# Order of the indirect transfers of an edge stage: four gathers, then four scatters, or one of each in turn

## The chip, the cores and the metric

The kernel runs on one core of a Trainium2 chip. The metric is the device time of one execution, in microseconds (us). A core has a matmul engine (PE, with its weight loads as PEld), a vector engine (DVE), a scalar engine (ACT), GpSimd (POOL) and a queue for plain transfers (SP). Here POOL issues all transfers whose rows are picked by an index (indirect transfers). 16 DMA engines move the bytes.

## The reference

A graph has 6250 nodes with 128 features and 100,000 edges, sorted by target node. The first layer gives each edge a two-layer network with batch norm and sums the results by target. The second layer is attention over each edge in both directions. Cut to that layer:

```
src_vec = concat([x[node_i], stf]);  tgt_vec = concat([x[node_j], ef, et])
q = relu(src_vec @ Wq + bq);  k = relu(tgt_vec @ Wk + bk);  v = tgt_vec @ Wv + bv
att = sum(q * k, per head) * SCALE
e = exp(att - segment_max(att, node_i)[node_i])
msg = e / segment_sum(e, node_i)[node_i] * v
out_emb = segment_sum(msg, node_i)
h = relu(concat([out_emb, x]) @ W1 + b1);  out = layernorm(x + h @ W2 + b2)
```

## The kernel before

The program is a series of stages with a barrier between them. The change lies in `l1_edges_ordered`, the edge stage of the second layer (names that begin with edgeso in the profile). The stage before it, `l1_nodes`, wrote a table `tn` in HBM with one row of 386 floats per node: its share of q, k and v, and where its messages begin. The stage after it, `l1_softmax`, reads the messages back by node.

The edges are cut into 196 groups of 512 (GROUPS), each of them four chunks of 128 (CG). A ring of four buffers (R) holds the groups in flight, and a loop of 49 iterations (T) has four turns, p = 0 to 3, one for each group n. For one group:

- SP loads the source indices `idx`, the edge features `ft` and `fe`, the target row numbers, and `win`, the table rows of the 128 nodes in which all targets of the group lie.
- POOL gathers the table rows of the 512 source nodes into `rows`, with four indirect transfers (L1569), one per chunk. Each adds to the semaphore `got`.
- PE multiplies the edge features with their weights (L1611, L1613). DVE adds the gathered rows (L1650, L1652) and works out the slots `to` of the messages (L1654). Only then PE adds the target rows with a one-hot matmul, in `join` (L1600).
- ACT applies relu and copies the value part of the source messages (L1676, L1681), then adds to `tv_ok`, for which PE waits before it reuses that PSUM buffer.
- DVE, in `finish`, multiplies q with k (L1629, one instruction with two operands in SBUF) and reduces to one score per head (L1632), which raises `msg_ok`. It does so for group n-1 after the additions of group n.
- ACT stores the target messages as one plain transfer. POOL scatters the source messages, four indirect transfers (L1576), one per chunk, three groups late (AH = 3): in turn n it scatters group n-3.

The order of the work on POOL is the order of the code. A turn is: wait for `idx_in`, four gathers, wait for `msg_ok` of group n-3, four scatters. The first three turns have no scatters, and after the last turn the scatters of three groups follow. `hold` is a wait with a small counter increment behind it. DVE and ACT wait for `put`, the landing of the scatters of group n-4, before they overwrite its message buffer. POOL waits for nothing else in the stage until its end.

Of the kernel before, what the change touches and what calls it, by code (L numbers as in the profile page):

```python
# [12 lines left out]
CG = 4  # L13
# [27 lines left out]
def turns(eng, count, body):  # L41

    body(0)
    if count > 1:
        with eng.Fori(1, count) as i:
            body(i)


def first(i):
    return isinstance(i, int) and i == 0  # L50
# [13 lines left out]
def hold(eng, sem, value, passed):  # L64

    eng.wait_ge(sem, value)
    eng.sem_inc(passed, 1)
# [1429 lines left out]
def l1_edges_ordered(nc, d, m):  # L1497
# [7 lines left out]
    R, AH = 4, 3  # L1505
    with ctx:
        wt, we = sb("wt", [DE, D]), sb("we", [P, 2 * D])
        idx = [sb(f"idx{p}", [P, CG], i32) for p in range(R)]
# [5 lines left out]
        rows = [sb(f"rows{p}", [P, CG, TN_W]) for p in range(R)]  # L1514
# [3 lines left out]
        msg = [[sb(f"msg{w}{p}", [P, CG, MSG_W]) for p in range(R)] for w in range(2)]  # L1518
        to = [sb(f"to{p}", [P, CG], i32) for p in range(R)]
# [6 lines left out]
        idx_in, f_in, t_in, got, put, stored = (  # L1526
            [sem(f"{x}{p}") for p in range(R)] for x in ("idx_in", "f_in", "t_in", "got", "put", "stored"))
        GOT = CG * 16
        T = GROUPS // R
        with nc.Block() as block:  # L1530
            @block.sync
            def _(sp):
                sp.dma_start(wt[:, :], d.wt).then_inc(w_in, 16)
                sp.dma_start(we[:, :], d.we).then_inc(w_in, 16)
                sp.wait_ge(zero_ok, 1)
                for w in range(2):
                    sp.dma_start(d.msg_of[w][EP:EP + SLOTS, :], zero[:, :]).then_inc(zero_out, 16)

                def body(i):
                    for p in range(R):  # L1540
                        n = i * R + p + 1
                        if not first(i):
                            sp.wait_ge(got[p], i * GOT)
                        sp.dma_start(idx[p][:, :], d.idx[ds(n - 1, 1), :, 0:CG].rearrange("a p c -> (a p) c")
                                     ).then_inc(idx_in[p], 16)
                        if not first(i):
                            sp.wait_ge(picked, n - R)
                        sp.dma_start(target[p][:, :],
                                     d.rowf[1, 0, ds(i * (R * GE) + p * GE, GE)].partition_broadcast(P)
                                     ).then_inc(t_in[p], 16)  # L1550
                        if not first(i):
                            hold(sp, mm, n - R, passed_sp)
                        sp.dma_start(ft[p][:, :], d.ft[:, ds(i * (R * GE) + p * GE, GE)]).then_inc(f_in[p], 16)
                        sp.dma_start(fe[p][:, :], d.fe[:, ds(i * (R * GE) + p * GE, GE)]).then_inc(f_in[p], 16)
                        if not first(i):
                            hold(sp, joined, n - R, passed_sp)
                        base = sp.value_load(m.bases[0:1, ds(n - 1, 1)], min_val=0, max_val=N)
                        sp.dma_start(win[p][:, :], d.tn[ds(base, P), 0:3 * D]).then_inc(f_in[p], 16)
                turns(sp, T, body)
                sp.wait_ge(zero_out, 32)  # L1560

            @block.gpsimd
            def _(g):
                def gather(i, p, n):


                    hold(g, idx_in[p], i * 16 + 16, passed)
                    for c in range(CG):
                        g.indirect_dma_start(rows[p][:, c, :], None, d.tn, bass.IndirectOffsetOnAxis(  # L1569
                            ap=idx[p][:, c:c + 1], axis=0)).then_inc(got[p], 16)  # L1570

                def scatter(p, n):

                    hold(g, msg_ok, n * 2, passed)
                    for c in range(CG):
                        g.indirect_dma_start(d.msg_of[0], bass.IndirectOffsetOnAxis(  # L1576
                            ap=to[p][:, c:c + 1], axis=0), msg[0][p][:, c, :], None).then_inc(put[p], 16)

                def body(i):
                    for p in range(R):  # L1580
                        n = i * R + p + 1
                        gather(i, p, n)
                        if not (first(i) and p < AH):
                            scatter((p - AH) % R, n - AH)
                turns(g, T, body)
                for n in range(GROUPS - AH, GROUPS):
                    scatter(n % R, n + 1)
                for p in range(R):
                    g.wait_ge(put[p], GOT * T)

# [587 lines left out]
```

## Time and profile before

| What | Value |
|---|---|
| Median of 3 runs | 4861.05 us (4855.33 to 4864.29) |
| Profiled execution, its own time | 4850.47 us |
| Its span, first to last instruction | 4848.5 us |
| Stretch of the changed stage | 1897 to 3993 us, 2096 us |
| POOL busy in that stretch | 1610.41 us, 1568 instructions |
| PE busy in that stretch | 1735.25 us, granted clock 0.79 |
| DMA share in that stretch | 0.68, 191 GB/s |

The stretch begins with the first gather and ends with the last scatter. The other stages take 1897 us ahead of it and 855 us behind it. A POOL instruction of the kind DMA_INDIRECT is the work of issuing one indirect transfer; its bytes land later. Between two of them the trace shows 0.30 us of idle time with the releaser "issue", which means that POOL waited for nothing that the profile shows. A wait that did hold POOL up has a semaphore's source as its releaser.

### The profile page before, as it was taken

The page shows a single profiled execution, that of the slowest core. Times are in us where ns is not written, and L with a number is a line of the kernel's source. Part 1 is how long each engine was busy: PE and PEld are TensorE (multiplying, and loading weights), DVE is VectorE, ACT ScalarE, POOL GpSimd, SP SyncE. Part 2 cuts the span into 40 slices and gives each one's busy share as a digit, 9 for nine tenths or more (in the row PEclk, how much of TensorE's full clock was granted, in tenths as well). Part 3 has the DMA queues.
Part 4 walks back from the last instruction along what each step waited for, and adds up shares of the span by engine and source line. Part 5 has one row for each costly group of instructions (what it writes and reads, how often), then busy time and mean ns, then how long its engine had stood idle before and what let it go on. Part 6 is the DMA issues. An engine that isn't in the chain of part 4 may idle for free. (4 is left out here: it accounts for less than half of the span.)

```text
span 4848.5 us, 73018 instructions
## 1 busy us (share of the span) xinstructions
PE 3981.5 (82%) x15135; PEld 2460.3 (51%) x15135; DVE 3078.5 (63%) x8016; ACT 1391.1 (29%) x2533; POOL 2855.9 (59%) x2801
## 2 busy tenths in 40 slices
PE   5777777787899955888888888888888868999995
PEld 3566565663499943444444444444444433443443
DVE  4777777776767765444444444444444448999996
ACT  1666666666544411111111111111111110000001
POOL 2777777770011124777777777777777774454440
PEclk8777878778999976877787778777778779999997
DMA  6777777777544434666666666666666658887883
GB/s 163 191 190 190 193 189 191 192 189 262 198 124 131 131 100 143 192 193 191 189 196 196 187 196 194 191 193 191 190 196 193 194 151 314 294 298 275 296 298 92
DMA packets 553042, 954.55 MB, mean 197 GB/s; under 512 B 133953, under 2 KB 337954, under 8 KB 526626
## 3 DMA queue, kind: packets, MB, share of 16 engines
q0 software_dynamic: 130016, 478.05, 32.5%
q1 hardware_dynamic: 344514, 361.28, 27.1%
q10 hardware_dynamic: 78464, 114.72, 6.7%
q14 instruction: 36, 0.29, 0.0%
q8 instruction: 12, 0.20, 0.0%
HBM read 774.17 MB, written 179.55 MB: 197 GB/s over the span
## 5 line engine op out<-in xcount | busy, mean ns | idle before, releaser
L649 POOL DMA_INDIRECT firsto_gs<-ta,firsto_idx x784 | 774.7, 988 | 309.0 <-issue 220.7
L1569 POOL DMA_INDIRECT edgeso_rows<-tn,edgeso_idx x784 | 811.0, 1034 | 247.3 <-issue 239.0
L1576 POOL DMA_INDIRECT msg_s<-edgeso_msg,edgeso_to x784 | 799.5, 1020 | 246.3 <-issue 238.3
L1611 PE MATMUL edgeso_ps<-edgeso_wt,edgeso_ft 64*128 64x128 f32 x1568 | 464.0, 384 | 360.3 <-ACT edgeso_msg L1681 340.4
L1845 PE MATMUL soft_ps<-soft_prod,ident 128*128 128x512 f32 x1600 | 713.0, 600 | 49.6 <-DVE soft_prod L1818 47.7
L1613 PE MATMUL edgeso_ps<-edgeso_we,edgeso_fe 128*128 128x256 f32 x1568 | 727.6, 555 | 0.0
L1676 ACT ACTIVATE edgeso_ftr<-edgeso_ps 128x512 f32<-128x512 f32 x392 | 212.8, 595 | 1786.2 <-PE edgeso_ps L1600 1786.2
L1650 DVE TENSOR_TENSOR edgeso_fs<-edgeso_ps,edgeso_rows 128x1024 f32<-128x1024 f32 x196 | 240.1, 1225 | 749.4 <-DMA edgeso_rows<-tn,edgeso_idx 593.7
L1600 PE MATMUL edgeso_ps<-edgeso_win,edgeso_pick 128*128 128x384 f32 x1568 | 676.7, 585 | 3.9 <-DVE edgeso_msg L1652 3.9
L1611 PEld LDWEIGHTS edgeso_ps<-edgeso_wt,edgeso_ft 64*128 64x128 f32 x1568 | 288.2, 229 | 749.1 <-issue 639.6
L1845 PEld LDWEIGHTS soft_ps<-soft_prod,ident 128*128 128x128 f32 x1600 | 298.7, 191 | 463.7 <-issue 343.3
L1600 PEld LDWEIGHTS edgeso_ps<-edgeso_win,edgeso_pick 128*128 128x128 f32 x1568 | 384.2, 245 | 254.6 <-issue 130.8
L1818 DVE TENSOR_TENSOR soft_prod<-soft_run,soft_w 128x2048 f32<-128x2048 f32 x200 | 449.6, 2290 | 1.3 <-ACT soft_w L1859 0.8
L689 PEld LDWEIGHTS firsto_ps<-ident,firsto_gs 128*128 128x128 f32 x1568 | 261.6, 246 | 364.3 <-DMA firsto_gs<-ta,firsto_idx 329.2
L689 PE MATMUL firsto_ps<-ident,firsto_gs 128*128 128x128 f32 x1568 | 287.7, 342 | 187.1 <-DMA firsto_gs<-ta,firsto_idx 186.8
L1629 DVE SCALAR_TENSOR_TENSOR edgeso_prod<-edgeso_fs,edgeso_ftr 128x1024 f32<-128x1024 f32 x196 | 240.0, 1225 | 314.6 <-ACT edgeso_msg L1681 314.4
L1613 PEld LDWEIGHTS edgeso_ps<-edgeso_we,edgeso_fe 128*128 128x128 f32 x1568 | 298.3, 238 | 125.1 <-issue 66.3
L1870 POOL DMA_INDIRECT soft_run<-msg_s,soft_at x103 | 96.6, 938 | 361.1 <-DVE soft_at L1742 360.1
L684 PE MATMUL firsto_ps<-firsto_pick,firsto_win 128*128 128x512 f32 x392 | 277.6, 797 | 0.4 <-ACT firsto_pick L706 0.4
L1870 POOL DMA_INDIRECT soft_run<-msg_t,soft_at x103 | 253.8, 2464 | 33.2 <-issue 32.9
L1006 POOL TENSOR_TENSOR thirdo_sums<-thirdo_sums,thirdo_part 128x64 f32 x196 | 60.0, 306 | 344.3 <-ACT thirdo_part L1046 327.2
L1632 DVE TENSOR_REDUCE edgeso_msg<-edgeso_prod 128x8 f32<-128x512 f32 x392 | 250.6, 681 | 6.7
(230 smaller groups left out, 5822.0 us busy)
## 6 DMA issues: line engine op xcount, KB each, us to landing
msg_t<-edgeso_msg ACTq DMA_DIRECT2D x196, 260.0 KB, 2.2
firsto_keyrow<-rowf SPq DMA_DIRECT2D x196, 256.0 KB
h<-firsto_h ACTq DMA_DIRECT2D x196, 256.0 KB
second_h<-h SPq DMA_DIRECT2D x98, 512.0 KB, 4.7
thirdo_h<-h SPq DMA_DIRECT2D x196, 256.0 KB, 2.7
edgeso_fe<-in_fe SPq DMA_DIRECT2D x196, 256.0 KB
edgeso_win<-tn SPq DMA_DIRECT2D x196, 192.0 KB
firsto_target<-rowf SPq DMA_DIRECT2D x196, 128.0 KB
```

What stands on the lines that cost most here:

```text
L649: g.indirect_dma_start(gs[k][:, c, :], None, d.ta, bass.IndirectOffsetOnAxis(ap=idx[k][:, c:c + 1], axis=0)).then_inc(got[k], 16)
L684: nc.tensor.matmul(ps[p][:, :], win[k][:, :], pick[p][:, :], start=True, stop=False, skip_group_check=True)
L689: last = nc.tensor.matmul(ps[p][:, c * P:(c + 1) * P], gs[k][:, c, :], m.ident[:, :], start=False, stop=True, skip_group_check=True)
L1569: g.indirect_dma_start(rows[p][:, c, :], None, d.tn, bass.IndirectOffsetOnAxis(ap=idx[p][:, c:c + 1], axis=0)).then_inc(got[p], 16)
L1576: g.indirect_dma_start(d.msg_of[0], bass.IndirectOffsetOnAxis(ap=to[p][:, c:c + 1], axis=0), msg[0][p][:, c, :], None).then_inc(put[p], 16)
L1600: last = nc.tensor.matmul(ps[p % 2][:, c, 0:3 * D], pick[p][:, c * P:(c + 1) * P], win[p][:, :], start=False, stop=True, skip_group_check= ...
L1611: nc.tensor.matmul(ps[p % 2][:, c, 0:D], ft[p][:, c * P:(c + 1) * P], wt[:, :], start=True, stop=False, skip_group_check=True)
L1613: last = nc.tensor.matmul(ps[p % 2][:, c, D:3 * D], fe[p][:, c * P:(c + 1) * P], we[:, :], start=False, stop=False, skip_group_check=True)
L1632: nc.vector.tensor_reduce(msg[w][p][:, :, D:MSG_W], prod[:, :, w * D:(w + 1) * D].rearrange("p c (h f) -> p c h f", h=HEADS), X, ALU.add). ...
L1818: nc.vector.tensor_tensor(prod[k % 2][:, half, :].rearrange("p s (h f) -> p s h f", h=HEADS), slots[:, half, 0:D].rearrange("p s (h f) -> ...
L1845: last = nc.tensor.matmul(ps[p], m.ident[:, :], prod[k % 2][:, c * TOP_UP:(c + 1) * TOP_UP, :], start=c == 0, stop=c == steps - 1)
L1870: g.indirect_dma_start(run[p][:, x, :, :].rearrange("p s f -> p (s f)"), None, flat, bass.IndirectOffsetOnAxis(ap=at[p][:, x:x + 1], axis= ...
```

## The change

`gather` and `scatter` now issue one chunk each. The waits stand in the turn's body. A turn is: wait for `idx_in`, gather chunk 0, wait for `msg_ok` of group n-3, and then scatter chunk c, gather chunk c+1, for c from 0 to 3 (the last one has no gather). The number of transfers, their sizes and their buffers stay as they are. The first three turns still have gathers alone, and the last three groups' scatters still stand in a row at the end.

```diff
--- before.py
+++ after.py
@@ -1561,30 +1561,32 @@
 
             @block.gpsimd
             def _(g):
-                def gather(i, p, n):
-
-
-                    hold(g, idx_in[p], i * 16 + 16, passed)
-                    for c in range(CG):
-                        g.indirect_dma_start(rows[p][:, c, :], None, d.tn, bass.IndirectOffsetOnAxis(
-                            ap=idx[p][:, c:c + 1], axis=0)).then_inc(got[p], 16)
-
-                def scatter(p, n):
-
-                    hold(g, msg_ok, n * 2, passed)
-                    for c in range(CG):
-                        g.indirect_dma_start(d.msg_of[0], bass.IndirectOffsetOnAxis(
-                            ap=to[p][:, c:c + 1], axis=0), msg[0][p][:, c, :], None).then_inc(put[p], 16)
+                def gather(p, c):
+                    g.indirect_dma_start(rows[p][:, c, :], None, d.tn, bass.IndirectOffsetOnAxis(
+                        ap=idx[p][:, c:c + 1], axis=0)).then_inc(got[p], 16)
+
+                def scatter(p, c):
+                    g.indirect_dma_start(d.msg_of[0], bass.IndirectOffsetOnAxis(
+                        ap=to[p][:, c:c + 1], axis=0), msg[0][p][:, c, :], None).then_inc(put[p], 16)
 
                 def body(i):
                     for p in range(R):
                         n = i * R + p + 1
-                        gather(i, p, n)
-                        if not (first(i) and p < AH):
-                            scatter((p - AH) % R, n - AH)
+                        behind = not (first(i) and p < AH)
+                        hold(g, idx_in[p], i * 16 + 16, passed)
+                        gather(p, 0)
+                        if behind:
+                            hold(g, msg_ok, (n - AH) * 2, passed)
+                        for c in range(CG):
+                            if behind:
+                                scatter((p - AH) % R, c)
+                            if c + 1 < CG:
+                                gather(p, c + 1)
                 turns(g, T, body)
                 for n in range(GROUPS - AH, GROUPS):
-                    scatter(n % R, n + 1)
+                    hold(g, msg_ok, (n + 1) * 2, passed)
+                    for c in range(CG):
+                        scatter(n % R, c)
                 for p in range(R):
                     g.wait_ge(put[p], GOT * T)
```

The order of POOL's instructions at the start of the stage, before (the number behind `rows` and `idx` is the ring's buffer; `msg_s` is the table of source messages in HBM):

```order
L1569 DMA edgeso_rows0<-tn,edgeso_idx0 128x386 x4
L1569 DMA edgeso_rows1<-tn,edgeso_idx1 128x386 x4
L1569 DMA edgeso_rows2<-tn,edgeso_idx2 128x386 x4
L1569 DMA edgeso_rows3<-tn,edgeso_idx3 128x386 x4
L1576 DMA msg_s<-edgeso_msg00,edgeso_to0 100368x130 x4
```

And now:

```order
L1565 DMA edgeso_rows0<-tn,edgeso_idx0 128x386 x4
L1565 DMA edgeso_rows1<-tn,edgeso_idx1 128x386 x4
L1565 DMA edgeso_rows2<-tn,edgeso_idx2 128x386 x4
L1565 DMA edgeso_rows3<-tn,edgeso_idx3 128x386
L1569 DMA msg_s<-edgeso_msg00,edgeso_to0 100368x130
L1565 DMA edgeso_rows3<-tn,edgeso_idx3 128x386
L1569 DMA msg_s<-edgeso_msg00,edgeso_to0 100368x130
L1565 DMA edgeso_rows3<-tn,edgeso_idx3 128x386
```

The gathers of the first three turns stay in one row. In the fourth turn, the first with scatters, three of its four gathers have moved behind the wait for the first group's messages.

Two turns of the loop on POOL, before (L66 is a counter's arithmetic in the wait):

```order
L1569 DMA edgeso_rows0<-tn,edgeso_idx0 128x386 x4
L66 ISA
L1576 DMA msg_s<-edgeso_msg01,edgeso_to1 100368x130 x4
L1569 DMA edgeso_rows1<-tn,edgeso_idx1 128x386 x4
L66 ISA
L1576 DMA msg_s<-edgeso_msg02,edgeso_to2 100368x130 x4
```

And now:

```order
L1565 DMA edgeso_rows0<-tn,edgeso_idx0 128x386
L66 ISA
L1569 DMA msg_s<-edgeso_msg01,edgeso_to1 100368x130
L1565 DMA edgeso_rows0<-tn,edgeso_idx0 128x386
L1569 DMA msg_s<-edgeso_msg01,edgeso_to1 100368x130
L1565 DMA edgeso_rows0<-tn,edgeso_idx0 128x386
L1569 DMA msg_s<-edgeso_msg01,edgeso_to1 100368x130
L1565 DMA edgeso_rows0<-tn,edgeso_idx0 128x386
L1569 DMA msg_s<-edgeso_msg01,edgeso_to1 100368x130
L1565 DMA edgeso_rows1<-tn,edgeso_idx1 128x386
L66 ISA
L1569 DMA msg_s<-edgeso_msg02,edgeso_to2 100368x130
```

Every indirect transfer now follows one of the other kind. The turn's first scatter and its wait stand three places earlier, and its last gather three places later.

## Rows read from the trace of the kernel before

**Rows 1.** Busy time by stretch: from:to, length; PE, PEld, DVE, ACT, POOL; clock, DMA, GB/s

```profile
1897.00:3993.00 2096.00, 1735.25 (x4704) 970.73 (x4704) 953.75 (x1372) 309.13 (x588) 1610.41 (x1568) 0.79 0.68 191
```

**Rows 2.** Page, costliest groups: two POOL lines; busy, mean ns, idle before, releaser

```profile
L1569 POOL DMA_INDIRECT edgeso_rows<-tn,edgeso_idx x784 | 811.0, 1034 | 247.3 <-issue 239.0
L1576 POOL DMA_INDIRECT msg_s<-edgeso_msg,edgeso_to x784 | 799.5, 1020 | 246.3 <-issue 238.3
```

**Rows 3.** Waits from 1895 to 3996 us: waiter, releaser, total us, times, longest

```profile
DVE edgeso_fs L1650 <- DMA edgeso_rows<-tn,edgeso_idx: 593.7, 136, 7.6
...
PE edgeso_ps L1611 <- ACT edgeso_msg L1681: 340.4, 194, 1.8
...
POOL msg_s L1576 <- DVE edgeso_msg L1632: 7.7, 1, 7.7
```

**Rows 4.** Timeline of POOL, one turn: start, us, engine, line, operation, idle before

```profile
3020.94 0.99 POOL L1569 DMA_INDIRECT edgeso_rows<-tn,edgeso_idx  x1 [0.30 <-issue]
3022.23 0.96 POOL L1569 DMA_INDIRECT edgeso_rows<-tn,edgeso_idx  x1 [0.30 <-issue]
3023.50 0.95 POOL L1569 DMA_INDIRECT edgeso_rows<-tn,edgeso_idx  x1 [0.30 <-issue]
...
3026.00 1.00 POOL L1576 DMA_INDIRECT msg_s<-edgeso_msg,edgeso_to  x1 [0.30 <-issue]
3027.30 0.98 POOL L1576 DMA_INDIRECT msg_s<-edgeso_msg,edgeso_to  x1 [0.31 <-issue]
```

**Rows 5.** Groups of instructions, the same turn (3020.9 to 3031.1): count, busy, mean ns

```profile
L1576 POOL DMA_INDIRECT msg_s<-edgeso_msg,edgeso_to x4 | 3.9, 980 | 1.2 <-issue 1.2
L1569 POOL DMA_INDIRECT edgeso_rows<-tn,edgeso_idx x4 | 3.8, 961 | 1.2 <-issue 1.2
```

**Rows 6.** Groups, that turn's first gather and its first scatter alone

```profile
L1569 POOL DMA_INDIRECT edgeso_rows<-tn,edgeso_idx x1 | 1.0, 988 | 0.3 <-issue 0.3
L1576 POOL DMA_INDIRECT msg_s<-edgeso_msg,edgeso_to x1 | 1.0, 998 | 0.3 <-issue 0.3
```

**Rows 7.** Groups, gathers with no scatters between (1909 to 1917), and scatters alone (3984 to 3993)

```profile
L1569 POOL DMA_INDIRECT edgeso_rows<-tn,edgeso_idx x7 | 6.6, 947 | 2.1 <-issue 2.1
L1576 POOL DMA_INDIRECT msg_s<-edgeso_msg,edgeso_to x8 | 7.8, 969 | 2.4 <-issue 2.1 <-DMA msg_s<-edgeso_msg,edgeso_to 0.3
```

**Rows 8.** Timeline of all engines near 3000 us: DVE and POOL

```profile
3000.76 1.23 DVE L1629 SCALAR_TENSOR_TENSOR edgeso_prod<-edgeso_fs,edgeso_ftr 128x1024 f32<-128x1024 f32 x1 [1.04 <-ACT edgeso_msg L1681]
3000.82 2.00 POOL L1569 DMA_INDIRECT edgeso_rows<-tn,edgeso_idx  x1 [0.30 <-issue]
```

**Rows 9.** One line, L1650 of DVE from 2000 to 2400 us, and what it waited for

```profile
L1650 DVE TENSOR_TENSOR edgeso_fs<-edgeso_ps,edgeso_rows x37: 1224/1225/1225, 2010.6 to 2391.9; 128x1024 f32<-128x1024 f32 x37
...
  PE edgeso_ps L1613: 75.2, 32
```

**Rows 10.** Timeline of POOL, start of the stage

```profile
1916.79 0.95 POOL L1569 DMA_INDIRECT edgeso_rows<-tn,edgeso_idx  x1 [0.30 <-issue]
...
1925.48 1.01 POOL L1576 DMA_INDIRECT msg_s<-edgeso_msg,edgeso_to  x1 [7.74 <-DVE edgeso_msg L1632]
```

**Rows 11.** Timeline of all engines, 3002 to 3016 us: one reduction, one scatter

```profile
3002.01 1.28 DVE L1632 TENSOR_REDUCE edgeso_msg<-edgeso_prod 128x8 f32<-128x512 f32 x2
...
3015.81 1.00 POOL L1576 DMA_INDIRECT msg_s<-edgeso_msg,edgeso_to  x1 [0.30 <-issue]
```

**Rows 12.** Timeline of all engines, 3971 to 3989 us, the end of the stage

```profile
3971.30 0.95 POOL L1569 DMA_INDIRECT edgeso_rows<-tn,edgeso_idx  x1 [0.30 <-issue]
...
3975.17 1.22 DVE L1650 TENSOR_TENSOR edgeso_fs<-edgeso_ps,edgeso_rows 128x1024 f32<-128x1024 f32 x1 [5.62 <-DMA edgeso_rows<-tn,edgeso_idx]
...
3984.46 1.28 DVE L1632 TENSOR_REDUCE edgeso_msg<-edgeso_prod 128x8 f32<-128x512 f32 x2
...
3988.27 0.97 POOL L1576 DMA_INDIRECT msg_s<-edgeso_msg,edgeso_to  x1 [0.30 <-issue]
```

## Prediction

> **What bounds the kernel now.** I read the stage table first: the changed stage takes 2096 us, with PE busy for 1735, POOL for 1610 and DMA at a share of 0.68 [rows 1]. By busy time PE looks like the bound. The waits say otherwise. POOL issues 1568 transfers there, 811.0 + 799.5 = 1610.5 us busy, and its idle time but for some 16 us is 239.0 + 238.3 us of "issue" [rows 2], 0.305 us ahead of each instruction. 1610.5 + 477.3 = 2088 of 2096 us. Its one wait for messages is 7.7 us long and comes once in 196 groups, while DVE waits 136 times for gathered rows [rows 3]. So POOL runs back to back from the fourth turn to the end, and nothing but the time that its own instructions take can lengthen or shorten the stage while that lasts. The DMA engines don't hold it up: of its idle time only 8.3 us at the very start, for the first indices (247.3 less 239.0 us in [rows 2]), end with a transfer's landing.
>
> PE is close behind. It idles only for ACT's `tv_ok`, 340.4 us in 194 waits [rows 3], which is its own loop and not the gathers. Early in the stage DVE's L1650 comes every (2391.9 - 2010.6) / 36 = 10.59 us and waits for PE in 32 of 37 cases [rows 9]. That is PE's cadence when POOL doesn't hold it. Keep that number as the floor of a turn.
>
> **What a turn of POOL costs.** The reader should look at the durations in order [rows 4]. The first gather takes 0.99 us, the second 0.96, the third 0.95; then the first scatter 1.00, the second 0.98. The pattern repeats in every undisturbed turn. Is it the switch from one kind of transfer to the other, or the wait that stands ahead of the first? At the start and the end of the stage there are waits at every fourth transfer too, but no switches: seven gathers average 947 ns and eight scatters 969 ns [rows 7]. So it is the switch. Four and four in a row take 4 x 0.961 + 4 x 0.980 = 7.76 us [rows 5]. Add 8 x 0.305 = 2.44 us of gaps.
>
> The rest is stalls. 193 turns of 7.764 us, twelve gathers of 0.947 and twelve scatters of 0.969 make 1521.4 us; POOL was busy for 1610.5. The 89 us between, 0.46 us a turn, come in single long instructions: at 3000.82 a gather takes 2.00 us, and it began 0.06 us after DVE's L1629, which ran until 3001.99 [rows 8]. Its remaining 0.83 us begin where L1629 ends. A transfer that starts inside L1629 waits for its end, 1.04 us at worst (2.00 - 0.96); one that is already under way isn't touched. With 1.23 us of L1629 against a slot of 1.27 us, some transfer nearly always starts inside, and where it does is a matter of phase. A turn is thus 7.76 + 2.44 + 0.46 = 10.66 us, just above PE's 10.59.
>
> The Trainium skill has a rule for this ("SBUF — State Buffer", section "Who interferes with whom"): a DVE instruction with two SBUF inputs contends with a GpSimd instruction that reads SBUF, and the one that comes second blocks fully. By that rule the trace agrees on POOL's side, where the 2.00 us row shows the block. The rule speaks against any order that puts transfers at the start of L1629; it gives the second rival below.
>
> **The change part by part.**
>
> Switches. Every transfer in turns 4 to 196 now follows one of the other kind. Each takes what the first of its kind takes now, 0.988 and 0.998 us [rows 6]: 4 x 0.988 + 4 x 0.998 = 7.94 us, 0.18 more than 7.76. In 193 turns that is +34.7 us. No turn of before has a kind that lasts for one transfer only, so this has to be bounded. Below: the price might need several of one kind to build up, and be nothing: 0. Above: the second transfer of a run still pays about 0.014 us (0.96 against 0.947), so a switch that never settles could pay that on top, 8 x 0.014 x 193 = 22 us more. I take the first-of-kind durations, as they are the nearest rows.
>
> Gaps. 1568 of them stay; the counter's arithmetic moves with its wait and hides in them as now. 0.
>
> Start. The first scatter waits for the first group's messages until 1925.48; the gathers of the fourth turn, the last at 1916.79, lie ahead of that wait [rows 10]. Now three of them stand behind it. They lose their cover: 3 x (0.95 + 0.305) = +3.8 us. POOL's whole train is that much later, and nothing gives it back, since POOL doesn't wait again. Should PE be the bound at that time, it is nothing.
>
> The wait for messages in the loop. It stands three slots earlier in its turn, 3 x 1.30 = 3.9 us, and behind it are now queued three gathers of the next group, for which DVE and then PE wait. In the early turns it stays where it was in time, since the start's 3.8 us moved everything on POOL. Later DVE follows the landing of the last gather, which is issued three slots later; so DVE's reduction comes 3.9 us later as well. The reduction that a scatter at 3015.81 needs ended at 3003.29 [rows 11]: 12.5 us to spare, 12.5 - 3.9 - 3.9 = 4.7 us left. I charge nothing. If single groups eat it up, PE's lateness is what POOL pays, up to some 10 us in all, as PE's cadence is shorter than POOL's new turn and catches up.
>
> The scatters' landing, for which DVE and ACT wait. The last scatter of a turn ends where it did, and the next use of the buffer comes after gathers that are now later. 0.
>
> The stalls. The number of L1629 stays 196. How they fall is a phase between DVE and POOL that I can't follow. I take today's mean, 0.46 us a turn, 0 change. Bounds: 0 and 1.04 us a turn.
>
> Transfers. The same bytes through the same queue, more evenly mixed with the scatters. A gather may land sooner. POOL waits for none of it: 0.
>
> End. The last gather ends at 3972.25, DVE adds its rows at 3975.17, and its scores are there at 3985.74, 13.5 us after the gather; the last group's scatters begin at 3988.27 [rows 12]. Now only nine scatters lie between, 9 x (0.969 + 0.305) + 0.3 = 11.8 us. A wait of 13.5 - 11.8 = +1.7 us appears.
>
> Sum: 34.7 + 3.8 + 1.7 = +40.2 us. On the profiled execution, 4850.5 us, that is 4890.7. It lies 10.6 us below the median of the runs, 4861.05, to which the same sum gives 4901. A turn should go from 10.66 to 10.84 us, and PE's floor of 10.59 lies below both.
>
> **The rivals.**
>
> No price for the switch (chance 0.14). If a run of one kind only gets faster after three or four transfers for another reason, single ones in turn cost 0.96 or less. For it: no row shows alternation. Against it: the drop comes at once with the second transfer, and the rise at once with the first of the other kind. Then only start and end are left, +5.5 us: 4867.
>
> The phase locks badly (0.16). Once DVE follows the landing of each gather, L1629 comes at a fixed distance from POOL's slots, and POOL's slots begin anew after each stall. For it: DVE waits for a gather's landing 136 times [rows 3], and more often if POOL is slower. Against it: PE takes unequal times, since its granted clock moves (0.79 is a mean of two levels), and DVE waits for it too. At 1.0 us a turn instead of 0.46 it costs 0.54 x 193 = 104 us on top: 4901 + 104 = 5005. It lies on the slow side as well.
>
> The phase falls well (0.09): faster, or as fast. L1629 begins just behind the start of a slot and ends before the next. The stall goes to about 0, and the turn to 7.94 + 2.44 = 10.38 us; from a stall of 0.21 us down, PE's 10.59 takes over. Then 193 x (10.59 - 10.66) = -13.5 us, and with PE as the bound the 3.8 us of the start go too: -13.5 + 1.7 = -12: 4849. For it: the slots are now all alike, 1.29 to 1.30 us, so that a lock can last. Against it: L1629 nearly fills a slot, so that this phase is narrow.
>
> The new wait bites (0.05): the 4.7 us don't last, and POOL is tied to PE's and ACT's loop from then on. One more wait of 0.2 us a turn would be 39 us: 4940.
>
> **How the numbers follow.** The forecast has 0.56: 4901 us, its own range 4882 to 4928 (the second-of-kind price above, half of the switch price below). The range that is to hold 8 of 10 reaches down to take in the case without a price, and up through partly locked stalls (0.4 us a turn more): 4857 to 4982. A measurement of this kernel tells a difference from no change from about 0.2%, 10 us. Faster by more than that is most of the case of the good phase, 0.08. Within it lie the case without a price and its neighbours, 0.16. Slower: 0.76.
>
> **What would show it.** In the trace after, undisturbed gathers of the loop take 0.99 and scatters 1.00 us, each of them, and the three first turns still 0.95. If single ones read 0.95 to 0.97, the switch has no price. POOL's busy time in the stage should rise from 1610 to about 1645 us, its idle time stay at 0.30 us a gap, with one wait of about 11 us at the first scatter and one of 1 to 3 us at the last group's. PE's idle time would grow, with waits of its `join` or of DVE for gathers. The stalls are read off as POOL's busy time less the sum of undisturbed ones: 89 us now; every 0.1 us a turn moves the time by 19 us. The forecast is wrong if that sum moves by more than 25 us, or if L1569's waits for DVE's messages recur within the loop.

## The result and the profile after

The changed kernel takes 4882.0 us (median of 8 runs, 4873.4 to 4890.8); the kernel before, beside it, 4866.1 us (8 runs, 4855.3 to 4869.5). The ratio is 1.0035 with a 95% interval of 1.0023 to 1.0046: slower by 16 to 17 us, where 40 were forecast. Direction, place and bound are as forecast; the size is less than half, and nearer to the 5.5 us of the rival without a price than to the forecast. The profiled execution took 4882.4 us, 32 us more than that of before, but 5 us of it lie ahead of the changed stage, and the profiled execution of before was a quick one of its kind (experiment 1).

The page's two lines of POOL, which answer to [rows 2]:

```profile
L1565 POOL DMA_INDIRECT edgeso_rows<-tn,edgeso_idx x784 | 828.0, 1056 | 248.0 <-issue 238.3
...
L1569 POOL DMA_INDIRECT msg_s<-edgeso_msg,edgeso_to x784 | 802.3, 1023 | 253.1 <-issue 238.0
```

Busy time is 828.0 + 802.3 = 1630.3 us, 19.8 more than before, and a gap is still 0.305 us. The median, smallest and largest duration of each kind, in ns:

```profile
L1565 POOL DMA_INDIRECT edgeso_rows<-tn,edgeso_idx x784: 945/973/2030, 1902.5 to 4004.6; - x196
```

```profile
L1569 POOL DMA_INDIRECT msg_s<-edgeso_msg,edgeso_to x784: 964/990/2001, 1931.2 to 4024.6; - x196
```

An undisturbed gather takes 0.973 us and an undisturbed scatter 0.990. The forecast had 0.988 and 0.998. Some 3 ns of that belong to this execution and not to the change: the gathers of the first layer (L649), which the change doesn't touch, are 3 ns longer in it too. Before first, then after:

```profile
L649 POOL DMA_INDIRECT firsto_gs<-ta,firsto_idx x784: 940/944/1453, 88.5 to 1100.4; - x196
```

```profile
L649 POOL DMA_INDIRECT firsto_gs<-ta,firsto_idx x784: 940/947/1472, 89.4 to 1101.2; - x196
```

POOL's timeline in the loop, to set beside [rows 4]; the columns are start, duration, engine, line, operation, idle before:

```profile
2999.72 0.97 POOL L1565 DMA_INDIRECT edgeso_rows<-tn,edgeso_idx  x1 [0.31 <-issue]
3001.00 0.99 POOL L1569 DMA_INDIRECT msg_s<-edgeso_msg,edgeso_to  x1 [0.30 <-issue]
3002.29 0.97 POOL L1565 DMA_INDIRECT edgeso_rows<-tn,edgeso_idx  x1 [0.30 <-issue]
3003.57 0.99 POOL L1569 DMA_INDIRECT msg_s<-edgeso_msg,edgeso_to  x1 [0.30 <-issue]
3004.86 1.94 POOL L1565 DMA_INDIRECT edgeso_rows<-tn,edgeso_idx  x1 [0.30 <-issue]
3007.11 0.99 POOL L1569 DMA_INDIRECT msg_s<-edgeso_msg,edgeso_to  x1 [0.30 <-issue]
```

The drop within a run is gone, since there are no runs, and each transfer sits between the first of a run (0.99, 1.00) and the last (0.95, 0.97). The fifth row is a stall, as in [rows 8]. DVE's two long instructions around it, from the timeline of all engines:

```profile
3002.93 1.23 DVE L1652 TENSOR_TENSOR edgeso_fs<-edgeso_ps,edgeso_rows 128x1024 f32<-128x1024 f32 x1 [4.93 <-DMA edgeso_rows<-tn,edgeso_idx]
3004.74 1.22 DVE L1631 SCALAR_TENSOR_TENSOR edgeso_prod<-edgeso_fs,edgeso_ftr 128x1024 f32<-128x1024 f32 x1
```

The scatter at 3003.57 begins inside the addition L1652, which is as long but reads one operand from PSUM, and takes its 0.99 us. The gather at 3004.86 begins inside the product (L1631 here, L1629 in before), which reads both from SBUF, and takes 1.94. The stalls in all: busy time less undisturbed time is 1630.3 - 193 x (4 x 0.973 + 4 x 0.990) - 23.0 = 91.9 us of stalls, against 89 before. (The 23.0 us are the twelve gathers and twelve scatters without a partner, as in the prediction.)

The waits in the stage, which answer to [rows 3]:

```profile
DVE edgeso_fs L1652 <- DMA edgeso_rows<-tn,edgeso_idx: 1025.9, 190, 7.5
...
PE edgeso_ps L1613 <- ACT edgeso_msg L1683: 340.3, 194, 1.8
...
PE edgeso_ps L1602 <- DVE edgeso_msg L1654: 70.9, 55, 6.8
...
POOL msg_s L1569 <- DVE edgeso_msg L1634: 15.0, 3, 11.2
```

DVE now waits for gathers in 190 groups instead of 136. PE still waits 340 us for ACT, its own loop, and besides 71 us for DVE's additions, a wait that the trace of before shows once, at 3.9 us: PE has become the follower. Its granted clock over the stage, the third figure from the end:

```profile
1897.00:4032.00 2135.00, 1695.78 (x4704) 934.13 (x4704) 943.10 (x1373) 309.00 (x588) 1630.29 (x1568) 0.82 0.66 188
```

That is 0.82 against 0.79 in [rows 1], with 40 us less of PE's busy time, and the stage is longer all the same. Start and end of the stage on POOL:

```profile
1919.05 0.95 POOL L1565 DMA_INDIRECT edgeso_rows<-tn,edgeso_idx  x1 [0.30 <-issue]
1931.20 1.01 POOL L1569 DMA_INDIRECT msg_s<-edgeso_msg,edgeso_to  x1 [11.20 <-DVE edgeso_msg L1634]
```

```profile
4004.59 0.97 POOL L1565 DMA_INDIRECT edgeso_rows<-tn,edgeso_idx  x1 [0.30 <-issue]
...
4013.43 0.96 POOL L1569 DMA_INDIRECT msg_s<-edgeso_msg,edgeso_to  x1 [1.27 <-DVE edgeso_msg L1634]
...
4020.78 0.97 POOL L1569 DMA_INDIRECT msg_s<-edgeso_msg,edgeso_to  x1 [2.55 <-DVE edgeso_msg L1634]
```

The first scatter's wait is 11.20 us instead of 7.74. At the end there are two new waits, 1.27 and 2.55 us, where one of 1.7 was forecast.

### The profile page after: what moved, and what is told of

Its sections match the earlier page's. It is cut to its first block and busy times, and to the rows that moved or that the text cites. A ratio compares the mean times of both kernels' runs of the same rounds, so it can differ in the third digit from the quotient of the medians.

```text
span 4880.5 us, 73018 instructions
## 1 busy us (share of the span) xinstructions
PE 3965.7 (81%) x15135; PEld 2438.9 (50%) x15135; DVE 3067.1 (63%) x8016; ACT 1391.7 (29%) x2533; POOL 2873.4 (59%) x2801
## 5 line engine op out<-in xcount | busy, mean ns | idle before, releaser
L1565 POOL DMA_INDIRECT edgeso_rows<-tn,edgeso_idx x784 | 828.0, 1056 | 248.0 <-issue 238.3
L649 POOL DMA_INDIRECT firsto_gs<-ta,firsto_idx x784 | 774.0, 987 | 309.8 <-issue 221.9
L1569 POOL DMA_INDIRECT msg_s<-edgeso_msg,edgeso_to x784 | 802.3, 1023 | 253.1 <-issue 238.0
L1652 DVE TENSOR_TENSOR edgeso_fs<-edgeso_ps,edgeso_rows 128x1024 f32<-128x1024 f32 x196 | 240.0, 1224 | 1054.1 <-DMA edgeso_rows<-tn,edgeso_idx 1025.9
L1602 PE MATMUL edgeso_ps<-edgeso_win,edgeso_pick 128*128 128x384 f32 x1568 | 657.8, 571 | 71.6 <-DVE edgeso_msg L1654 70.9
L1615 PE MATMUL edgeso_ps<-edgeso_we,edgeso_fe 128*128 128x256 f32 x1568 | 704.2, 539 | 0.0
L1602 PEld LDWEIGHTS edgeso_ps<-edgeso_win,edgeso_pick 128*128 128x128 f32 x1568 | 362.1, 235 | 330.4 <-issue 202.8
L684 PE MATMUL firsto_ps<-firsto_pick,firsto_win 128*128 128x512 f32 x392 | 288.1, 825 | 0.2 <-ACT firsto_pick L706 0.2
L1631 DVE SCALAR_TENSOR_TENSOR edgeso_prod<-edgeso_fs,edgeso_ftr 128x1024 f32<-128x1024 f32 x196 | 239.1, 1220 | 49.2 <-ACT edgeso_msg L1683 49.2
```

The source lines that it names most:

```text
L649: g.indirect_dma_start(gs[k][:, c, :], None, d.ta, bass.IndirectOffsetOnAxis(ap=idx[k][:, c:c + 1], axis=0)).then_inc(got[k], 16)
L684: nc.tensor.matmul(ps[p][:, :], win[k][:, :], pick[p][:, :], start=True, stop=False, skip_group_check=True)
L1602: last = nc.tensor.matmul(ps[p % 2][:, c, 0:3 * D], pick[p][:, c * P:(c + 1) * P], win[p][:, :], start=False, stop=True, skip_group_check= ...
L1615: last = nc.tensor.matmul(ps[p % 2][:, c, D:3 * D], fe[p][:, c * P:(c + 1) * P], we[:, :], start=False, stop=False, skip_group_check=True)
```

## The experiments

The theory after the result: POOL's own issue time sets the stage, and the change costs what the switches cost there, 18 us, with a few more at the ends. Rivals: the gathers that land later cost in the loop; the moved wait costs; the stalls of POOL behind L1629 shifted; or the two first profiles aren't comparable. In the table, the stage's length is from the first gather's start to the last scatter's end, and stalls are worked out as above, with each order's own undisturbed durations. The fences with the edits tell them in short and are not the code itself; those of experiments 2, 3, 4, 7 and 8 stand against the order of before.

| Kernel | Stage, us | POOL busy | of it stalls | Ratio to before (95%) |
|---|---|---|---|---|
| before | 2095.8 | 1610.5 | 89 | |
| 1 before again | 2105.7 | 1615.9 | 95 | 1.0002 (0.9993 to 1.0012) |
| after | 2123.0 | 1630.3 | 92 | 1.0035 (1.0023 to 1.0046) |
| 9 after again | 2130.5 | 1636.0 | 102 | 1.0036 (1.0022 to 1.0049) |
| 2 pairs | 2117.6 | 1628.8 | 90 | 1.0036 (1.0023 to 1.0050) |
| 3 rotated | 2091.8 | 1601.6 | 80 | 0.9991 (0.9981 to 1.0001) |
| 4 eights | 2107.2 | 1617.3 | 102 | 1.0003 (0.9994 to 1.0012) |
| 5 no product, old order | 2090.1 | 1530.2 | 9 | 0.9986 (0.9977 to 0.9995) |
| 6 no product, new order | 2089.9 | 1543.4 | 9 | 0.9980 (0.9971 to 0.9990) |
| 7 wait early | 2101.4 | 1612.1 | 91 | 1.0001 (0.9991 to 1.0010) |
| 8 one and three | 2107.8 | 1618.4 | 85 | 1.0026 (1.0017 to 1.0035) |
| 10 one SBUF operand, split | 2010.1 | 1526.1 | 5 | 0.9804 (0.9791 to 0.9818) |
| 11 the same, new order | 2032.7 | 1544.0 | 9 | 0.9844 (0.9830 to 0.9857) |
| 12 one SBUF operand | 2682.0 | 1533.5 | 12 | 1.1180 (1.1163 to 1.1197) |

### 1 and 9: the same two kernels again

No edit.

> The kernel before, once more, for a second profile of it. Theory A (the change's cost on POOL is the switches, and stalls stay as they were): POOL's busy time in the stage is within 10 us of 1610, of which stalls 80 to 100 us, and the ratio is 1.000. Theory B (the stalls are a matter of phase and vary by tens of us from run to run, so that the first profiles of before and after can't be subtracted): the stalls differ from 90 us by more than 15.

> The changed kernel once more, for a second profile of it. Theory A (the change's price is its switches, at 0.973 and 0.990 us a transfer, 18 us in the stage, and some 3 us at either end, less what before waits in its early turns): undisturbed durations as in the first profile, stalls 80 to 105 us, ratio 1.0025 to 1.0045. Theory B (the first profile's durations were that execution's own): the undisturbed durations differ by more than 3 ns.

Experiment 1 showed undisturbed durations as before and 95 us of stalls; its stage is 10 us longer than that of the first profile. Part of this is in a wait that the first profile had once, at 7.7 us:

```profile
POOL msg_s L1576 <- DVE edgeso_msg L1632: 12.3, 5, 7.1
```

It now comes five times, 12.3 us in all: 7.1 us for the first scatter, and four waits of 1.3 us in the early turns, each some 1.0 us over the usual gap. So the old order can run into messages early on, where PE is behind; the first profile of before happened to slip by them. The median durations in experiment 9, in ns:

```profile
L1565 POOL DMA_INDIRECT edgeso_rows<-tn,edgeso_idx x784: 942/970/2026, 1896.2 to 4005.6; - x196
```

```profile
L1569 POOL DMA_INDIRECT msg_s<-edgeso_msg,edgeso_to x784: 963/987/2017, 1924.8 to 4025.8; - x196
```

Both are 3 ns less than in the first profile of after, just within theory A, and L649's median is 944 ns again, as in both profiles of before. So 0.970 and 0.987 are the durations to set against before's, and the switches cost 193 x (4 x 0.970 + 4 x 0.987 - 7.764) = 12.4 us; the first profile's 3 ns on 1568 transfers are 4.7 us that only look like switches. Experiment 9 has 102 us of stalls, and two early waits where the first profile of after had none. The stages differ by 7 to 10 us between executions of one kernel, and the two pairs of profiles give 27 and 25 us for the change, the medians 16 and 22.

### 2: pairs

```diff
-for c in range(CG): gather; for c in range(CG): scatter
+gather 0, gather 1, wait, scatter 0, scatter 1, gather 2, gather 3, scatter 2, scatter 3
```

> Two gathers, two scatters, in turn. Theory A (the price of a switch depends only on the place in the run: first of its kind +0.042/+0.027 us, second +0.014/+0.015): undisturbed gathers take 0.988 and 0.960, scatters 0.996 and 0.984, base 7.86 us a turn, +19 us in the stage, with some 2 us at the start and 2 at the end: ratio 1.004 to 1.005. Theory B (the price grows with how many of the other kind went before; after one it is 0.973/0.990): the first gather takes 0.975 to 0.985 after two scatters and the second 0.95, base 7.80 to 7.84, +8 to +15 us: ratio 1.002 to 1.0035.

POOL's timeline, two scatters and two gathers:

```profile
3005.14 1.00 POOL L1569 DMA_INDIRECT msg_s<-edgeso_msg,edgeso_to  x1 [0.30 <-issue]
3006.45 0.98 POOL L1569 DMA_INDIRECT msg_s<-edgeso_msg,edgeso_to  x1 [0.30 <-issue]
3007.73 0.99 POOL L1565 DMA_INDIRECT edgeso_rows<-tn,edgeso_idx  x1 [0.30 <-issue]
3009.03 0.97 POOL L1565 DMA_INDIRECT edgeso_rows<-tn,edgeso_idx  x1 [0.31 <-issue]
```

A pair shows the first two places of a run of four, 0.988 and 0.960, 0.996 and 0.984 in the medians: theory A in its durations. The ratio, 1.0036, is between the two ranges expected and the same as the changed kernel's. The base of a turn is 7.86 us with four switches in it. The changed kernel has eight, and its base is no longer: 7.83 us in experiment 9, 7.85 in the first profile. So a switch costs less than half as much where it is to a single transfer.

### 3: rotated

```diff
-four gathers, wait, four scatters
+three gathers, wait, four scatters, the fourth gather
```

> Three gathers, the wait, four scatters, the fourth gather: runs of four of a kind as in before, but the last gather of a group is issued as late as in the changed kernel. Theory A (POOL's own time sets the stage, late gathers cost nothing in the loop): base 7.76 us a turn as before, +1.3 us at the start, +3 us at the end: ratio 1.000 to 1.0015. Theory B (a late last gather costs in the loop, since DVE and PE follow it, or shifts where the stalls fall): stalls well above 90 us or waits of POOL for messages in the loop, ratio 1.003 or more.

Theory B falls. The last gather of each group is issued where the changed kernel has it, and nothing is lost: the ratio is 0.9991, a little below theory A's range, and its interval just includes 1. The page's lines of POOL:

```profile
L1569 POOL DMA_INDIRECT msg_s<-edgeso_msg,edgeso_to x784 | 840.5, 1072 | 250.4 <-issue 238.0
...
L1565 POOL DMA_INDIRECT edgeso_rows<-tn,edgeso_idx x784 | 761.1, 971 | 248.1 <-issue 238.4
```

840.5 + 761.1 = 1601.6 us, all undisturbed durations as in before. The stalls are 80 us, 9 fewer; whether that is this order's phase or this execution's can't be told from one profile. The late gather is ruled out as a cost of this size, and so is a rise of the stalls that comes with it.

### 4: eights

```diff
-per turn: four gathers, wait, four scatters
+per two turns: four gathers, wait, four gathers, four scatters, wait, four scatters
```

> Two turns merged: eight gathers, then eight scatters. Theory A (price by place in the run): half the switches, undisturbed gathers 0.988, 0.960, then six at 0.946, scatters 0.996, 0.984, six at 0.969; base 7.71 us a turn against 7.76, -10 us, of which PE's cadence of 10.59 us lets some -8 us through; start and end +5: ratio 0.998 to 1.001. Theory B (price by how many of the other kind went before): the first gather after eight scatters takes over 1.00 us, and nothing is won: ratio 1.000 to 1.002.

POOL's timeline around the switch from eight scatters to eight gathers:

```profile
3009.82 0.97 POOL L1569 DMA_INDIRECT msg_s<-edgeso_msg,edgeso_to  x1 [0.30 <-issue]
3011.09 0.99 POOL L1565 DMA_INDIRECT edgeso_rows<-tn,edgeso_idx  x1 [0.30 <-issue]
3012.39 0.96 POOL L1565 DMA_INDIRECT edgeso_rows<-tn,edgeso_idx  x1 [0.30 <-issue]
```

After eight scatters the first gather takes 0.99 us, as after four. Theory B's rise over 1.00 doesn't come: the price has its full size after two of the other kind. The base fell by 5 to 6 us in the stage, half of what theory A gave, as all durations were 3 ns up in this execution (L649 reads 947 ns here too), and the stalls, 102 us, took it back. No gain.

### 5 and 6: without the product

```diff
-step(v, scalar_tensor_tensor(prod, fs, 0.0, ftr, ALU.max, ALU.mult), prod_ok, n)
+step(v, memset(prod[:, 0, 0:1], 0.0), prod_ok, n)
-tensor_reduce(msg[w][p][:, :, D:MSG_W], prod[...])
+tensor_reduce(msg[w][p][:, :, D:MSG_W], fs[p % 2][...])
```

> The kernel before without the product L1629 (left out: the scores are reduced from the unmultiplied sums, so the output isn't the reference's); with it go the stalls and 1.2 us of DVE per group. Theory A (POOL's own time, stalls among it, sets the stage, with PE's loop right below): POOL's turn could be 7.76 + 2.44 = 10.20 us, PE takes over at some 10.6, POOL begins to wait for messages, the stage shrinks by 0 to 15 us: ratio 0.997 to 1.000. Theory B (PE had more room than the early cadence shows): the turn goes to 10.2 us, -89 us, ratio 0.982.

> The changed kernel without the product L1629 (left out in the same way, output not the reference's). POOL's turn could be 7.85 + 2.44 = 10.29 us. Theory A (the change costs only because POOL sets the pace): with PE at some 10.6 us a turn the 0.095 us of the switches are hidden, and this is within 5 us of e5. Theory B (the alternation costs something else, in the DMA queues or in late gathers): it stays 15 us or more above e5. Theory C (PE has room, POOL still sets the pace): 18 us above e5 too, but with turns near 10.3 us and no waits of POOL in the loop.

Of 89 us of stalls 9 are left without L1629, and by the trace 8 of these lie in transfers that begin inside DVE's one-hot instruction, which writes `pick`. DVE's additions in experiment 5, and what they waited for:

```profile
L1649 DVE TENSOR_TENSOR edgeso_fs<-edgeso_ps,edgeso_rows x180: 1223/1224/1226, 1998.8 to 3896.5; 128x1024 f32<-128x1024 f32 x180
...
  PE edgeso_ps L1613: 621.7, 180
```

```profile
POOL msg_s L1576 <- DVE edgeso_msg L1631: 68.8, 33, 3.4
```

One group each (3896.5 - 1998.8) / 179 = 10.60 us, every wait of DVE's addition for PE, and POOL waits for messages 33 times in this stretch. That is the floor of 10.59 us that the prediction read from the early turns, though DVE has 1.2 us less to do in a group. The same in experiment 6, with the new order:

```profile
L1651 DVE TENSOR_TENSOR edgeso_fs<-edgeso_ps,edgeso_rows x179: 1223/1225/1225, 2009.4 to 3899.8; 128x1024 f32<-128x1024 f32 x179
...
  PE edgeso_ps L1615: 516.6, 141
  DMA edgeso_rows<-tn,edgeso_idx: 126.6, 38
```

(3899.8 - 2009.4) / 178 = 10.62 us. POOL's undisturbed gathers and scatters take 0.971 and 0.987 us there, so the switches are paid, 13 us of busy time, but behind PE: the stages are 2090.1 and 2089.9 us, and both kernels end within 3 us of each other. Where POOL doesn't set the pace, the change costs nothing: together with experiment 3 this shows that its cost is POOL's issue time. It also shows how little room there was: 80 us of stalls taken out of before gave 7 us by the ratio.

### 7: the wait alone

```diff
-four gathers, wait, four scatters
+one gather, wait, three gathers, four scatters
```

> The order of before, four gathers and four scatters, with only the wait for messages moved behind the first gather. Theory A: no price for switches, undisturbed durations as before; the first scatter's wait grows from 7.7 to some 11.5 us, +3.8 us at the start, perhaps given back where before waits for messages in its early turns: ratio 1.000 to 1.001. Theory B (the wait's new place is what costs in the changed kernel): +15 us, ratio 1.003.

The wait for the first messages now holds up a gather:

```profile
POOL edgeso_rows L1565 <- DVE edgeso_msg L1635: 10.2, 1, 10.2
```

10.2 us instead of 7.7 or 7.1, and no wait recurs in the loop. The ratio is 1.0001. The moved wait costs 3 us at the start. Whether it saves waits of the early turns one profile can't tell, as the first profile of before had none either. Of the 16 us it is at most those 3.

### 8: one and three

```diff
-four gathers, wait, four scatters
+gather 0, wait, scatter 0, gathers 1 to 3, scatters 1 to 3
```

> Gather, scatter, three gathers, three scatters: four switches a turn, as in pairs, but with runs of one and three. Theory A (a transfer's time depends on the kinds of the last two): gathers 0.988, 0.973, 0.960, 0.946, scatters 0.990, 0.996, 0.984, 0.969; base 7.81 us a turn, +9 us against before: ratio 1.001 to 1.003. Theory B (a fixed price per switch, however it is spread, 0.098 us a pair of them): base 7.86 us as in pairs, ratio 1.003 to 1.005.

POOL's timeline, the last two of three scatters, then the next turn's single gather and single scatter, then gathers:

```profile
3005.41 0.98 POOL L1569 DMA_INDIRECT msg_s<-edgeso_msg,edgeso_to  x1 [0.30 <-issue]
3006.70 0.97 POOL L1569 DMA_INDIRECT msg_s<-edgeso_msg,edgeso_to  x1 [0.30 <-issue]
3007.98 0.99 POOL L1565 DMA_INDIRECT edgeso_rows<-tn,edgeso_idx  x1 [0.30 <-issue]
3009.28 0.98 POOL L1569 DMA_INDIRECT msg_s<-edgeso_msg,edgeso_to  x1 [0.30 <-issue]
3010.56 0.98 POOL L1565 DMA_INDIRECT edgeso_rows<-tn,edgeso_idx  x1 [0.30 <-issue]
3011.85 0.96 POOL L1565 DMA_INDIRECT edgeso_rows<-tn,edgeso_idx  x1 [0.30 <-issue]
```

The sum is theory A's: 3.88 us of gathers and 3.94 of scatters, a base of 7.82 us, +12 us in the stage, ratio 1.0026. Its single values are not: the gather behind a lone scatter took 0.984 us instead of 0.973, the lone scatter 0.982 instead of 0.990, so the kinds of the last two transfers don't settle a duration. Theory B, a fixed price per switch, falls too. What is shown is the order of cost: above eight transfers in long runs of their kind (4 x 0.946 + 4 x 0.969 = 7.66 us), a turn pays 0.10 us with one run of four of each kind, 0.16 with runs of one and three, 0.17 one by one (experiment 9; 0.19 in the first profile with its 3 ns) and 0.20 in pairs. The 0.16 and 0.17 are too near to be told apart. Why an issue takes longer behind one of the other kind, no run shows.

### 10, 11 and 12: a version that beats both

The stalls and PE's loop are each in the way of the other, as experiment 5 shows. Experiment 10 takes out both. ACT no longer copies q and k of the target side out of PSUM, but applies relu to DVE's sums in SBUF; DVE reads the other operand from PSUM; and reading, and so PE's wait for the buffer, goes in two halves of two chunks.

```diff
-ACT: ftr = relu(ps)            # two instructions, after joined
+ACT: fs = relu(fs)             # one instruction, after added
-DVE: prod = max(fs, 0) * ftr   # one instruction
+DVE: for each half, after ACT's copy of the half: prod = max(ps, 0) * fs  # two instructions
-PE: wait tv_ok (n - 2), then four chunks
+PE: wait prod_ok of the first half, two chunks, wait for the second half, two chunks
```

> The order of before. ACT applies relu to the sums in place, and DVE multiplies them with the other operand read from PSUM, in two halves of two chunks, so that no DVE instruction has two SBUF operands, and PE may start on the first two chunks of a buffer while the last two are still read. Theory A (stalls come from the two SBUF operands alone, and PE's floor from its wait for the whole buffer): POOL has no stalls, its turn is 7.76 + 2.44 = 10.20 us, PE waits less, -80 to -89 us: ratio 0.982 to 0.986. Theory B (PE's loop gets no shorter, as its clock falls with the idle time gone or DVE's product comes late): a turn of 10.5 us or more with waits of POOL for messages, ratio 0.994 or more.

> The same with the changed order, one gather and one scatter in turn. Theory A (POOL's own time sets the pace, without stalls, so the switches count in full and nothing of phase is left in it): POOL's base 7.85 us a turn, 18 us over e10, and 3 to 7 us more at start and end: ratio to e10 1.004 to 1.005. Theory B (PE sets the pace in both): within 5 us of e10.

> As e10, with the buffer read and freed as a whole. Theory A: no stalls of POOL here either, but PE waits for ACT's copy and then DVE's product, 0.6 + 1.4 us and two hand-overs, 0.3 us longer a group than in before; PE's loop of some 10.9 us sets the pace, POOL waits for messages: ratio 1.005 to 1.015. Theory B (PE isn't the bound even then): a turn of 10.2 us, ratio 0.984.

The page's lines of POOL in experiment 10, four and four:

```profile
L1578 POOL DMA_INDIRECT msg_s<-edgeso_msg,edgeso_to x784 | 771.0, 983 | 244.4 <-issue 230.7
L1571 POOL DMA_INDIRECT edgeso_rows<-tn,edgeso_idx x784 | 755.1, 963 | 247.9 <-issue 228.7
```

771.0 + 755.1 = 1526.1 us, 5 us over the undisturbed 1521.4. A turn is 10.2 us, the stage 86 us shorter than in the first profile of before (96 than in experiment 1), and the kernel takes 4763.7 us (median of 5), 0.9804 of before, a larger gain than the 0.982 to 0.986 expected. With the new order, experiment 11:

```profile
L1571 POOL DMA_INDIRECT msg_s<-edgeso_msg,edgeso_to x784 | 778.5, 993 | 249.6 <-issue 226.1
L1567 POOL DMA_INDIRECT edgeso_rows<-tn,edgeso_idx x784 | 765.5, 976 | 247.3 <-issue 230.5
```

778.5 + 765.5 = 1544.0 us, 17.9 more. The stage is 22.7 us longer and the kernel 4784.6 us, 20.9 more than experiment 10. Here hardly a stall blurs the comparison. The undisturbed durations are 0.971 and 0.987 us, so 13 us of the 17.9 are switches, 193 x (7.832 - 7.764), or 14 by the medians of experiment 10; the other 4 to 5 are transfers that begin inside the one-hot instruction. The rest of the stage's 22.7 us is the start (9.8 us instead of 5.8 for the first scatter) and one wait of 1.6 us at the end. The sum is theory A's, and this is the cleanest measurement of the change.

Experiment 12 was right in its cause and far off in its size. PE waits for the whole buffer, and POOL for messages; the waits of 110 groups, from 2500 to 4000 us:

```profile
POOL msg_s L1578 <- DVE edgeso_msg L1640: 393.0, 110, 3.8
...
PE edgeso_ps L1614 <- DVE edgeso_prod L1635: 235.5, 110, 2.1
```

POOL waits in every turn, 393.0 / 110 = 3.6 us. Of PE, 235.5 / 110 = 2.1 us of waiting a group, 0.4 us more than in before; by that alone a turn would be 11 us. It is 13.65. The other 2.6 us are PE's busy time at a lower granted clock, in the stretch from 2000 to 3900 us (the clock is the third figure from the end), experiment 12 first, experiment 10 below:

```profile
2000.00:3900.00 1900.00, 1602.10 (x3340) 888.58 (x3340) 689.26 (x1116) 230.22 (x279) 1087.84 (x1112) 0.63 0.53 150
```

```profile
2000.00:3900.00 1900.00, 1581.38 (x4456) 887.72 (x4454) 949.35 (x1865) 340.45 (x560) 1446.72 (x1488) 0.81 0.70 199
```

PE was granted 0.63 instead of 0.79 to 0.82, and 0.62 or 0.63 in every stretch of the stage. With 24 matmuls a group it is busy for 11.5 us a group in experiment 12, 8.5 in experiment 10 and 8.9 in [rows 1]. Experiment 10 doesn't take out that wait altogether either, 322.5 us in 110 waits over the whole stage of 196 groups:

```profile
PE edgeso_ps L1614 <- DVE edgeso_prod L1635: 322.5, 110, 5.9
```

Why the longer, regular wait goes with a lower clock stays open; no run varied it alone.

## Why the prediction was right and wrong, by its own steps

**The bound: right.** POOL back to back, DMA not in the way, PE's loop as the floor at 10.59 us. Experiments 5 and 6 show the floor, and experiment 10 that the same transfers fit into a turn of 10.2 us.

**The switches: the step that failed.** "Each takes what the first of its kind takes now" gave 34.7 us. The first profile gives 193 x (4 x 0.973 + 4 x 0.990 - 7.764) = 17.0 us, of which 4.7 us are that execution's 3 ns. Without these the switches cost 12 to 14 us: 12.4 in experiment 9, 13 in experiment 6 against 5, 13 to 14 in experiment 11 against 10. The term was mis-sized by a factor of two and a half; the rows read for it belonged to another situation. A first of its kind in [rows 6] follows four of the other kind; a lone transfer follows one. The prediction had a clue in hand, as one sees afterwards: the second of a run is still dearer than the third, so what happened two transfers ago matters, and a lone transfer has one of its own kind there. With 0.014 us of the 0.042 of a first gather put down to that, a lone one comes to 0.974; measured 0.973. For scatters the same sum gives 0.981, measured 0.990 and 0.987, and experiment 8 shows that such a sum doesn't hold for every order. The bounds, 0 and 22 us on top, held it. The forecast's own range had its lower edge, 4882, where the measurement fell; by the terms that it names, half of the price below and the second-of-kind price above, it would have been 4884 to 4923 and not 4882 to 4928.

**Start: right in size.** The wait is 3.5 us longer, 3.8 forecast. That nothing gives it back isn't sure: the prediction had no waits of POOL in the early turns, and experiment 1 has 4 us of them in the old order, experiment 9 has 2 us in the new one, the two first profiles have none. Experiment 7, the start's cost alone, is at 1.0001.

**End: right in place, small.** 1.7 forecast, 3.2 measured: (1.27 - 0.30) + (2.55 - 0.30). The sum had the wait for the last group and missed the one for the group before it.

**The wait in the loop, gaps, landing of scatters: right at nothing.** No wait recurs between the early turns and the last. In the first profile of after a group's reduction ends 6.3 us before its first scatter in the median, 2.4 at least; 4.7 were forecast.

**Stalls: near no change, and that by luck, since the prediction couldn't follow the phase.** 89 and 95 us in before, 92 and 102 after: 3 and 8 us more, in a quantity that differs by 5 to 10 us between executions of one kernel. The phase neither locks well nor badly. Whether a few us of the change are stalls stays open.

So the parts are 17.0 (switches, with the 3 ns) + 3.5 + 3.2 + 2.8 (stalls) = 26.5 us of the 27.2 in the first pair of profiles. In the second pair, experiments 1 and 9, they are 12.4 + 7.7 (stalls) + 4.7 (idle time, the waits at both ends less the early ones) = 24.8 us. The medians say 16 to 22, with intervals of some 6 us to either side. The last few us are within what profiles of one kernel differ by.

The rival without a price (4867 us, a ratio of 1.001) falls, but by little. The sign given for it was single transfers at 0.95 to 0.97, and experiment 9 has gathers at 0.970. What tells is POOL's busy time, 20 us up in both pairs of profiles and 13 and 18 in the pairs without the stalls, and the ratio's interval, which begins at 1.0023. The bad phase falls, as does the good one. The new wait doesn't bite, since no wait recurs in the loop of after once the early turns are over.

## What to carry to other kernels

The duration of a cheap, repeated instruction is read off for its position in a sequence; when a change makes a sequence that the trace doesn't have, the nearest rows bound the cost but don't give it, and the value between the bounds deserves the wider spread. Where an engine issues back to back, its own time per instruction is the stage, so two transfer kinds are better issued in runs of their own; longer runs than four gained nothing here. Before taking a bound away, look how close the next one is: 89 us of stalls were worth under 10 us until PE's loop was shortened with them, and then both together were worth some 90.

## What the runs showed of the hardware

- An indirect transfer's issue on POOL takes 0.946 us (gather) or 0.969 us (scatter) in a run, 0.988 and 0.996 as the first after two or more of the other kind, 0.960 and 0.984 as the second, and 0.970 and 0.987 when the kinds alternate (medians of experiments 2 and 9). A whole execution can read 3 ns more (after, experiment 4), so compare with a line that the change doesn't touch. With waits of 3.6 us ahead of the first scatter it still takes 0.996 (experiment 12).
- In the trace of before, 165 issues begin 0.03 to 1.07 us after the start of L1629, which has two SBUF operands. They end 0.81 to 0.87 us after its end, at worst 1 us late, and make up 87 of the 89 us of stalls. The 18 that begin in its last 0.13 us take at most 2 ns more, the 131 that are under way when it starts at most 10; so the prediction's "A transfer that starts inside L1629 waits for its end" was a little too wide.
- The 187 issues that begin inside L1650, as long as L1629 but with one operand in PSUM, take at most 3 ns more. The product itself, in four instructions of 0.41 us with one operand in PSUM each, lengthens none (experiment 10).
- The rule that the prediction took from the Trainium skill ("SBUF — State Buffer", "Who interferes with whom") is borne out by that on POOL's side. On DVE's side it isn't seen: where L1629 comes second, in those 131 cases, its median is 1.225 us as in the others.
- With 0.4 us more waiting a group, PE ran at a granted clock of 0.63 instead of 0.79, and the kernel took 12% longer (experiment 12). That the wait causes the lower clock is not shown.
